# Attention slot of a vision-transformer layer: another order of the projections and of VectorE's products

**Profiler page.** One profiled execution on the slowest core, in us unless ns is written; L12 is line 12 of the kernel. 1 busy time (PEld: TensorE's weight loads), 2 busy tenths in 40 slices (PEclk: granted clock), 3 DMA queues, 4 the chain that ended last, 5 costly groups with the idle time before them and its releaser, 6 DMA issues. The chain is left out here.

```text
span 661.7 us, 17014 instructions
## 1 busy us (share of the span) xinstructions
PE 600.5 (91%) x5894; PEld 457.4 (69%) x5970; DVE 492.3 (74%) x782; ACT 435.5 (66%) x692; POOL 450.2 (68%) x433
## 2 busy tenths in 40 slices
PE   2799966889989989999869899999999999999997
PEld 1355534777767767777648588787878788787885
DVE  3312224768678775878649999999999999999996
ACT  0066652555556555656457788888888788888895
POOL 0231113777577756677607788998989899898996
PEclk9999987789889997999998999999999999999999
DMA  8878801112111111112003000000000000000000
GB/s 207 234 198 219 218 17 50 63 64 76 51 51 64 64 51 52 64 64 70 33 1 128 0 2 13 1 12 1 12 0 0 12 0 12 0 12 0 12 1 13
DMA packets 19479, 35.45 MB, mean 54 GB/s; under 512 B 3324, under 2 KB 12668, under 8 KB 19420
## 3 DMA queue, kind: packets, MB, share of 16 engines
q1 hardware_dynamic: 18016, 31.65, 15.7%
q10 hardware_dynamic: 1404, 2.98, 1.8%
HBM read 20.17 MB, written 1.61 MB: 33 GB/s over the span
## 5 line engine op out<-in xcount | busy, mean ns | idle before, releaser
L1287 POOL TENSOR_TENSOR hidden<-act_out 128x392 f32<-128x392 f32 x256 | 275.9, 1094 | 51.9 <-ACT act_out L1245 45.9
L1245 ACT ACTIVATE act_out<-scaled,vec 128x784 f32<-128x784 f32 x256 | 237.7, 946 | 47.7 <-DVE scaled L1182 24.6
L1182 DVE TENSOR_TENSOR scaled<-psum,scales 128x784 f32<-128x784 f32 x256 | 243.6, 969 | 14.9 <-PE psum L1118 9.3
L1137 PE MATMUL psum<-hidden,w_sb 128*128 128x392 f32 x384 | 157.0, 491 | 0.0
L1116 PE MATMUL psum<-f_hi,w_hi 128*128 (+1 forms) x256 | 144.2, 563 | 2.7 <-DVE f_lo L1173 2.2
L1118 PE MATMUL psum<-f_hi,w_lo 128*128 (+1 forms) x256 | 87.9, 343 | 0.0
L1117 PE MATMUL psum<-f_lo,w_hi 128*128 (+1 forms) x256 | 87.5, 342 | 0.0
L901 DVE TENSOR_TENSOR term<-psum,const 128x392 f32<-128x392 f32 x128 | 65.2, 558 | 13.0 <-POOL q_sum L1004 9.2
L1004 POOL TENSOR_TENSOR k_sum<-term,swapped 128x392 f32<-128x392 f32 x32 | 33.7, 1052 | 60.4 <-DMA swapped<-term 59.4
L1137 PEld LDWEIGHTS psum<-hidden,w_sb 128*128 128x128 f32 x384 | 70.3, 188 | 0.8
L1116 PEld LDWEIGHTS psum<-f_hi,w_hi 128*128 128x128 f32 x256 | 49.0, 191 | 30.0 <-DVE f_lo L1173 2.3
(11 more groups left out here) (151 smaller groups left out, 1258.2 us busy)
## 6 DMA issues: line engine op xcount, KB each, us to landing
swapped<-term SPq DMA_DIRECT2D x128, 98.0 KB, 2.0
patch<-in_patches SPq DMA_DIRECT2D x28, 367.5 KB, 4.3
shifts<-in_shifted_w SPq DMA_DIRECT2D x4, 600.0 KB, 12.6
scales<-in_w SPq DMA_DIRECT2D x8, 256.0 KB, 4.6
w_sb<-in_w SPq DMA_DIRECT2D x8, 256.0 KB, 5.0
out<-result SPq DMA_DIRECT2D x8, 196.0 KB, 1.9
patch<-in_patches ACTq DMA_DIRECT2D x4, 367.5 KB, 12.9
scales<-in_w_qkv ACTq DMA_DIRECT2D x1, 768.0 KB, 22.7
```

The costliest lines, as they stand in the source:

```text
L1137: pe.matmul(to, w2_sb[:, c, :], hidden[:, c % HIDDEN, :], start=(c == 0), stop=False).then_inc(down_done, 1)
L1182: nc.vector.tensor_tensor(scaled[:, c % DEPTH, :].rearrange("p (i t) -> p i t", i=2), psum[:, c % DEPTH, 0:T].unsqueeze(1).broadcast_to([1 ...
L1245: nc.scalar.activation(act_out[:, c % DEPTH, :], scaled[:, c % DEPTH, :], ACT.Gelu, bias=vec[:, V_B1 + c:V_B1 + c + 1]).then_inc(gelu_done, 1)
L1287: nc.gpsimd.tensor_tensor(hidden[:, c % HIDDEN, :], act_out[:, c % DEPTH, 0:T], act_out[:, c % DEPTH, T:2 * T], ALU.add).then_inc(hidden_d ...
```

**Old kernel.**

- time, median of 3 runs: 659.97 us (656.34 to 661.71)
- the profiled execution: 663.47 us, span 661.7 us
- PE (TensorE) busy in the span: 600.5 us, 91%
- DVE (VectorE) busy: 492.3 us, 74%
- ACT (ScalarE) busy: 435.5 us, 66%
- POOL (GpSimd) busy: 450.2 us, 68%
- PE busy in the stretch from 170 to 345 us: 160.46 of 175.00 us
- mean granted TensorE clock in the span, and from 170 to 345 us: 0.961, 0.94 of full speed

**Reference program.**

```python
qkv = xn @ w_qkv                       # split into q, k, v; 8 heads of 64
q = apply_rope(q)                      # x * cos + rot * sin, rot swaps neighbouring features
k = apply_rope(k)
attn = jnp.einsum('bhnd,bhmd->bhnm', q, k) * scale
attn = jax.nn.softmax(attn, axis=-1)
out = jnp.einsum('bhnm,bhmd->bhnd', attn, v)
return out @ w_out
```

**Patch.** In a slot, TensorE's order was values, key projection, query projection; it becomes key projection, values, query projection. VectorE's order was the values' low part, then sine of the key, sine of the query, cosine of the key, cosine of the query; it becomes sine of the key, cosine of the key, sine of the query, the values' low part, cosine of the query. The function `rope` is given one side instead of making both. The waits inside the functions stay as they were.

```diff
                     if out_proj:
                         project_out(g - 1, 0)
                         project_out(g - 1, 1)
+                    if exists(g):
+                        project(g, j, odd, K)
                     if exists(g) and exists(v_item(g, j, odd)):
                         values(*v_item(g, j, odd))
                     if exists(g):
-                        project(g, j, odd, K)
                         project(g, j, odd, Q)
...
-                def rope(g, j, part):
-                    n = PAIRS * g + j
-                    for side in (K, Q):
-                        dve.wait_ge(proj_done, 2 * n + side + 1)
-                        if not (known(g) and n == 0):
-                            dve.wait_ge(rope_done, 2 * n - 1 + side)
-                        nc.vector.tensor_tensor(images(term[:, 2 * side + part, :]), images(psum[:, BANK_QK[side], :], WIDE)[:, :, 0:N],
-                                                (cos, sin)[part], ALU.mult).then_inc(term_done[2 * side + part], 1)
+                def rope(g, j, side, part):
+                    n = PAIRS * g + j
+                    dve.wait_ge(proj_done, 2 * n + side + 1)
+                    if not (known(g) and n == 0):
+                        dve.wait_ge(rope_done, 2 * n - 1 + side)
+                    nc.vector.tensor_tensor(images(term[:, 2 * side + part, :]), images(psum[:, BANK_QK[side], :], WIDE)[:, :, 0:N],
+                                            (cos, sin)[part], ALU.mult).then_inc(term_done[2 * side + part], 1)
...
+                    if exists(g):
+                        rope(g, j, K, SIN)
+                        rope(g, j, K, COS)
+                        rope(g, j, Q, SIN)
                     if exists(g) and exists(v_item(g, j, odd)):
                         low_values(*v_item(g, j, odd))
                     if exists(g):
-                        rope(g, j, SIN)
-                        rope(g, j, COS)
+                        rope(g, j, Q, COS)
```

**Predicted.** The prediction took TensorE, busy about 92% of the 170 to 345 us stretch, to set the attention stage's pace. Its terms summed as 660 - 10 - 3 + 2 = 649 us, range 637 to 660.

**Outcome.** The edit saved 1.0% of the run time.

| | before | after |
|---|---|---|
| time, median of 16 runs each | 659.03 us (655.17 to 667.75) | 653.22 us (645.33 to 659.65) |
| ratio after / before | | 0.9895, 95% interval 0.986 to 0.9931 |
| span of the profiled execution | 661.7 us | 655.5 us |
| PE busy in the span | 600.5 us | 599.3 us |

A forecast was written before the change was run, and what follows sets the result against it.

The forecast's parts named there:

- Filling TensorE's wait for the row maximum: Slot head: the key's projection hides nearly all of TensorE's wait for the row maximum before the values; 10 us saved.
- The earlier key sine product: VectorE: key's sine product need not follow the values' low part; swap, key sum and negation come earlier; 3 us saved.
- The late low part of the values: VectorE: values' low part, third in line behind the query's sine product, uses up most margin before scores; 2 us lost.
- The way to a slower kernel: If the query sum comes no earlier, scores start 0.6 us late in all 32 slots: 669 us; slower chance 0.11.

**Why the prediction was right about the sum and wrong about two of its terms.**

**What happened.** The main cause of the gain is that the key's sine product starts earlier, 1.48 us after the row maximum that opens a slot instead of 2.54 us (medians of 25 slots). The swap of its rows, GpSimd's key sum and the negation follow it, and the negation, for which TensorE's maxima in the next slot wait, ends at 7.81 instead of 9.04 us. In the kernel before the maxima started at 9.43 us, and in 13 of the 25 slots within 0.5 us of the negation's end: the chain held about half of the slots. After the change it has 0.9 us to spare by the medians (8.69 - 7.81), and the maxima follow so closely in 6 slots. Two runs show that the chain is the cause and not the filled wait. With VectorE taking the key's products first and the values' low part second, but TensorE in its old order, the wait at the head was as large as before (18.2 us of weight-load idle), the maxima followed the negation that closely in 4 slots, and the kernel took 0.9913 of the time before (0.9874 to 0.9951). With TensorE's new order alone the wait at the head was filled, the maxima followed the negation that closely in 14 slots, and the kernel was slower, 1.012 (1.0054 to 1.0186).

Of this chain the swap is the largest part: from the start of the sine product, which itself takes 0.56 us, to the start of the key sum it is 3.6 us in the median of the changed kernel's 25 slots. The profile gives 2.0 us from issue to landing of one such DMA of 98 KB, and a swap is two of them. The change left the swap as it was and started it earlier. The Trainium skill ("DMA: Bandwidth & Descriptors", Anatomy of one DMA) puts a fixed cost of about 2.0 us on each DMA of GpSimd's path, whatever its size. The DMAs here are issued by SyncE, which is another path; their 2.0 us is near that figure, and no run here shows how much of it is fixed.

**Filling TensorE's wait for the row maximum, counted as 10 us saved: the wait was real, its worth was wrong.** It fell as forecast, from 17.6 to 5.5 us of weight-load idle over the stage. But TensorE's new order alone, which fills it as fully, gained nothing: its idle came back at the maxima (weight-load idle there 7.5 to 11.8 us, matmul idle for the negation 4.5 to 6.1 us). When the key's projection in the changed kernel was made to wait for the row maximum, so that the head was empty again, the time was still 0.9926 of before (0.9893 to 0.9959), against 0.9895 with the head filled. So the fill is worth about 0.3% or 2 us in the changed kernel, not the 1.5% that was counted, and with overlapping intervals this is not told from nothing. The failed step is to take a wait's idle time as saved when a later wait of the same slot is held by a chain that does not pass through the first.

**The earlier key sine product, counted as 3 us: right in kind, too small.** The direction and the chain were named rightly. The size was taken from the maxima's idle that the trace put down to the negation (3.9 us in the stretch from 170 to 345 us), and that idle is only what is left after the other waits of the slot. By itself, on TensorE's old order and with the low part ahead of the query's products, the earlier product was worth 0.87% or 5.8 us.

**The late low part of the values, counted as 2 us lost: right in kind, its size not settled.** The scores' wait for it is 11.7 us over the stage of the changed kernel, where before there was none. With the low part moved ahead of the query's sine product that wait was gone and the median was 647.65 us, 5.6 us below the changed kernel (0.9826 against 0.9895, with overlapping intervals). But at a like granted clock only about 1 us of this is left: 650.29 and 651.64 us against 650.68 to 654.99 us at 0.968, and 645.02 against 645.33 us at 0.981. So the wait is not shown to have cost more than the 2 us counted. On TensorE's old order it seems to have cost more: with the low part late VectorE's new order showed no gain (0.9983 of the time before, 0.994 to 1.0025), and with the low part ahead of the query's sine product it gained (0.9913, 0.9874 to 0.9951), though these intervals overlap slightly as well.

**The way to a slower kernel, that the query sum would come too late and the scores start 0.6 us late in every slot: it came true in part.** The query sum did come earlier (its median end is 2.49 instead of 3.19 us into the slot), as it stands behind the negation on GpSimd, so the scores waited for the low part in 15 slots and not in all 32.

The forecast of 649 us stood against 653.22 us measured: a gain of 11 us was forecast and 6 to 7 us came. That the sum came near is in part luck: the fill was counted at 10 us and measured at about 2, the earlier sine product was counted at 3 us and measured at 5.8, and the second error made up for a part of the first.

What stays open: a kernel with the fill alone, at an unchanged start of the key's sine product, was not tried. With the low part ahead of the query's sine product the fill may be worth more (0.9826 with it and 0.9913 without it; the sine product starts 0.17 us earlier as well, the granted clocks differ, and the intervals overlap). The slowing by TensorE's new order alone fits the sine product's later start (2.97 us), but its one trace does not show all of it, and a part of it goes with a lower granted clock.

**What to carry to other kernels.**

In a software-pipelined slot several chains close on the same engine; before an idle time is booked as saved, follow each later wait of the slot back to its source and ask whether that source moves too. Put first, on every engine, the product at the head of the longest chain that ends in another slot, here the one that feeds a DMA and then two operations that follow each other on one engine. Compare times of single runs at a like granted clock before a small difference is booked. An operation that itself waits for another engine (here the query's sine product) should not stand ahead of one that is ready and that the busiest engine waits for: exchanging the two took the scores' wait for the low part away, though in the changed kernel the gain at a like clock was only about 1 us.

**What the runs showed that was not expected.**

The two halves of the change do not add: alone, TensorE's order gave +1.2% and VectorE's -0.2% (which is not told from nothing), together they gave -1.05%. TensorE's early projection is of no use while VectorE takes the key's product behind the values' low part, which then comes later: the sine product starts at 2.97 instead of 2.54 us. VectorE's order alone does bring the product forward, to 1.70 us against 1.48 us with both, but the scores then wait 12.2 us for the low part. With the low part ahead of the query's sine product VectorE's half gains 0.87% without TensorE's, so only the first half needs the other.
